# A routed expert layer: one one-hot tile per pair of batches, 64-row scatter matmuls, and gate and value on three PSUM banks

## The edit

The rows of one tile now serve both batches of a pair: rows 0 to 63 mark the tokens of the even batch, rows 64 to 127 those of the odd one, so that there are 8 `flat` and 8 `put` tiles per expert and no filled rows. The turning needs one matmul per pair where it needed two that accumulate. The put-back multiplies rows 0 to 63 and rows 64 to 127 on their own, by 64-row matmuls that alternate between the two halves of the array and write to two banks. The bank for this is taken from gate and value, which now rotate over three banks in place of four.

```diff
-        put = [sp.sb(f"put{i}", [P, S, P], F32R) for i in range(2)]
-        place = [sp.sb(f"place{i}", [P, S]) for i in range(2)]
-        flat = sp.sb("flat", [P, S, P], BF16)
+        put = [sp.sb(f"put{i}", [P, NB, P], F32R) for i in range(2)]
+        place = [sp.sb(f"place{i}", [P, NB]) for i in range(2)]
+        flat = sp.sb("flat", [P, NB, P], BF16)
...
-        p_gate = [sp.ps(f"p_gate{i}", [P, BANK]) for i in range(2)]
-        p_value = [sp.ps(f"p_value{i}", [P, BANK]) for i in range(2)]
+        p_gv = [sp.ps(f"p_gv{i}", [P, BANK]) for i in range(3)]
...
-        p_take, p_put = sp.ps("p_take", [P, BANK]), sp.ps("p_put", [P, BANK])
+        p_take, p_put = sp.ps("p_take", [P, BANK]), sp.ps("p_put", [P, 2, BANK])
+        p_gate = [p_gv[2 * f % 3] for f in range(M1)]
+        p_value = [p_gv[(2 * f + 1) % 3] for f in range(M1)]
...
                 for b in range(4):
-                    mm = accumulate(pe, bank[:, b * P:(b + 1) * P],
-                                    [(flat[:, 2 * (4 * i + b) + odd, :], c["ident_b"][:]) for odd in range(2)])
+                    mm = pe.matmul(bank[:, b * P:(b + 1) * P], flat[:, 4 * i + b, :], c["ident_b"][:],
+                                   start=True, stop=True)
...
             def put_back(e, par, cc, q):
...
-                for odd in range(2):
-                    mm = accumulate(pe, p_put[:, odd * F:(odd + 1) * F],
-                                    [(put[par][:, 2 * (4 * cc + q) + odd, :], y[:, q, :]) for y in (y_hi, y_lo)])
+                for y in (y_hi, y_lo):
+                    for odd in range(2):
+                        rows = slice(CAP * odd, CAP * odd + CAP)
+                        mm = pe.matmul(p_put[:, odd, 0:F], put[par][rows, 4 * cc + q, :], y[rows, q, :],
+                                       start=y is y_hi, stop=y is y_lo)
                 mm.then_inc(put_made, 1)
...
+            def free_bank(n, f, a):
+
+                z = 2 * f + a
+                before, was = (z - 3, n) if z >= 3 else ((6, 7, 5)[z], n - 1)
+                wait(pe, hid_ok if before % 2 else silu_ok, 4 * was + before // 2 + 1)
+
+            def expand(par, cc, n, f, a, bank, made):
+                free_bank(n, f, a)
...
             wide = [P, 4, P]
```

More of the change, by code:

```diff
@@ L1484, in build_router @@
         shifted, exped, steps = sp.sem("shifted"), sp.sem("exped"), sp.sem("steps")
-        none_ok, half_ok = sp.sem("none_ok"), [sp.sem(f"half_ok{i}") for i in range(HALVES)]
+        half_ok = [sp.sem(f"half_ok{i}") for i in range(HALVES)]
         twice_ok, slots_made, slots_ok = sp.sem("twice_ok"), sp.sem("slots_made"), sp.sem("slots_ok")
@@ L1494, in cut_r1 @@
                     pool.tensor_tensor(r1_lo[:], r1[:], r1_hi[:].bitcast(F32), ALU.subtract).then_inc(r1_lo_ok, 1)
-            pool.memset(slot_i[:], -1.0).then_inc(none_ok, 1)
             norm.gpsimd(pool, beside=cut_r1)
@@ L1614, in _ @@
             dve.wait_ge(slots_made, 1)
-            dve.wait_ge(none_ok, 1)
             for odd in range(2):
@@ L1619, in _ @@
                 dve.tensor_copy(slot_w[rows, :, :], src[:, 0, :, odd, :]).then_inc(slots_ok, 1)
-                dve.tensor_copy(slot_i[rows, :, :].rearrange("p (b odd) e -> p b odd e", odd=2)[:, :, odd, :],
-                                src[:, 1, :, odd, :]).then_inc(slots_ok, 1)
+                dve.tensor_copy(slot_i[rows, :, :], src[:, 1, :, odd, :]).then_inc(slots_ok, 1)
     sp.close()
@@ L1638, in build_ffn1 @@
         xn = [keep.sb(f"xn{i}", [P, S, F], BF16) for i in range(3)]
-        slot_i, slot_w = keep.sb("slot_i", [P, S, E1]), keep.sb("slot_w", [P, NB, E1])
+        slot_i, slot_w = keep.sb("slot_i", [P, NB, E1]), keep.sb("slot_w", [P, NB, E1])
         weights = Weights(keep, w12_d, w3_d)
@@ L1700, in build_flat @@
                 pool.sem_inc(put_begun, 1)
-                for s in range(S):
-                    mark(flat[:, s, :], e, par, s, flat_ok)
+                for b in range(NB):
+                    mark(flat[:, b, :], e, par, b, flat_ok)
             def build_put(e, par):
@@ L1706, in build_put @@
                 pool.sem_inc(put_begun, 1)
-                for s in range(S):
-                    if s >= NB and s % 2 == 0 and not (isinstance(e, int) and e < 2):
-                        pool.wait_ge(put_made, 8 * e - 12 + (s - NB) // 2 + 1)
+                for b in range(NB):
+                    if b >= 4 and not (isinstance(e, int) and e < 2):
+                        pool.wait_ge(put_made, 8 * e - 12 + b - 3)
                         pool.sem_inc(put_begun, 1)
-                    mark(put[par][:, s, :], e, par, s, put_ok)
+                    mark(put[par][:, b, :], e, par, b, put_ok)
             def expert(e, par, before, more):
@@ L1725, in turn_put @@
                 n = 2 * e + i
-                pe.wait_ge(flat_ok, S * e + NB * (i + 1))
+                pe.wait_ge(flat_ok, NB * e + 4 * (i + 1))
                 if bank is p_take:
@@ L1747, in put_back @@
                 m = 2 * e + cc
-                pe.wait_ge(put_ok, S * e + NB * (cc + 1))
+                pe.wait_ge(put_ok, NB * e + 4 * (cc + 1))
                 pe.wait_ge(y_lo_ok, 4 * m + q + 1)
                 wait(pe, added, 4 * m + q)
-                for odd in range(2):
-                    mm = accumulate(pe, p_put[:, odd * F:(odd + 1) * F],
-                                    [(put[par][:, 2 * (4 * cc + q) + odd, :], y[:, q, :]) for y in (y_hi, y_lo)])
+                for y in (y_hi, y_lo):
[3 more added lines that the diff above has]
+                                       start=y is y_hi, stop=y is y_lo)
                 mm.then_inc(put_made, 1)
@@ L1760, in put_last @@
                     put_back(e - 1, 1 - par, 1, q)
-            def expand(par, cc, n, f, a, bank, free, made):
-                wait(pe, free, 4 * n + f - 1)
+            def free_bank(n, f, a):
[4 more added lines that the diff above has]
+                free_bank(n, f, a)
                 cols = slice(f * P, (f + 1) * P)
-                accumulate(pe, bank[f % 2][:], [t for k in range(K) for t in three(
+                accumulate(pe, bank[f][:], [t for k in range(K) for t in three(
                     w12_hi[par][:, a, k, cols], w12_lo[par][:, a, k, cols],
@@ L1780, in expert @@
                     for f in range(M1):
-                        expand(par, cc, n, f, 0, p_gate, silu_ok, gate_made)
+                        expand(par, cc, n, f, 0, p_gate, gate_made)
                         if f < 3:
                             put_last(e, par, before, cc, f)
-                        expand(par, cc, n, f, 1, p_value, hid_ok, value_made)
+                        expand(par, cc, n, f, 1, p_value, value_made)
                         if cc == 0 and f % 2:
@@ L1803, in _ @@
             turn_put(0, 0, 0)
-            turn_put(0, 0, 1, bank=p_put)
+            turn_put(0, 0, 1, bank=p_put[:, 0, :])
             take_tiles(0, 0, 0, 0)
-            take_tiles(0, 0, 0, 1, bank=p_value[1])
+            take_tiles(0, 0, 0, 1, bank=p_gv[2])
             run(pe, expert)
@@ L1840, in expert @@
                         wait(act, hid_ok, 4 * n + f - 1)
-                        act.activation(silu[f % 2][:], p_gate[f % 2][:], ACT.Silu).then_inc(silu_ok, 1)
+                        act.activation(silu[f % 2][:], p_gate[f][:], ACT.Silu).then_inc(silu_ok, 1)
                         if f == 1:
@@ L1863, in _ @@
             copy_take(0, 0, 0)
-            copy_take(0, 0, 1, bank=p_put)
+            copy_take(0, 0, 1, bank=p_put[:, 0, :])
             copy_xe(0, 0, 0)
-            copy_xe(0, 0, 1, bank=p_value[1])
+            copy_xe(0, 0, 1, bank=p_gv[2])
             run(act, expert)
@@ L1873, in take_slots @@
                 wait(dve, y_lo_ok, 8 * (e - 1))
-                wait(dve, put_ok, S * (e - 1))
+                wait(dve, put_ok, NB * (e - 1))
                 dve.tensor_copy(weight[par][:].unsqueeze(2), column(slot_w, e)).then_inc(weight_ok, 1)
@@ L1887, in add @@
                 wait(dve, added, 4 * m + q)
-                dve.tensor_tensor(h[:, s:s + 2, :], h[:, s:s + 2, :], p_put[:].rearrange("p (b f) -> p b f", b=2),
-                                  ALU.add).then_inc(added, 1)
+                dve.tensor_tensor(h[:, s:s + 2, :], h[:, s:s + 2, :], p_put[:, :, 0:F], ALU.add).then_inc(added, 1)
             def cut_next(e, more, cc, k):
@@ L1913, in expert @@
                         wait(dve, hid_lo_ok, 4 * n + f - 1)
-                        dve.tensor_tensor(hid[f % 2][:], p_value[f % 2][:], silu[f % 2][:], ALU.mult)\
+                        dve.tensor_tensor(hid[f % 2][:], p_value[f][:], silu[f % 2][:], ALU.mult)\
                             .then_inc(hid_ok, 1)
@@ L1938, in _ @@
             dve.wait_ge(weight_ok, 2)
-            wide = [P, NB, P]
+            wide = [P, 4, P]
             for i in range(2):
-                tiles = slice(NB * i, NB * i + NB)
+                tiles = slice(4 * i, 4 * i + 4)
```

(4 more changed lines are left out.)

## What the kernel has to compute

```python
def _L1_ffn_ref(hidden_states, router_w1, router_w2, w1, w2, w3):
    b, s, d = hidden_states.shape        # here 16, 128, 256
    e = w1.shape[0]                      # 16 experts, DFF = 512
    cap = CAPACITY                       # 64
    router_logits = jax.nn.silu(hidden_states @ router_w1) @ router_w2
    expert_probs = jax.nn.softmax(router_logits.transpose(0, 2, 1), axis=-1)
    expert_weights, token_indices = jax.lax.top_k(expert_probs, cap)
    expert_weights = expert_weights / (expert_weights.sum(-1, keepdims=True) + 1e-09)
    expert_inputs = jax.vmap(lambda h, i: h[i])(hidden_states, token_indices)
    gate = jax.nn.silu(jnp.einsum('becd,edf->becf', expert_inputs, w1))
    value = jnp.einsum('becd,edf->becf', expert_inputs, w2)
    expert_out = jnp.einsum('becf,efd->becd', gate * value, w3)
    weighted = expert_out * expert_weights[..., None]
    def combine(idx, vals):
        return jnp.zeros((s, d), vals.dtype).at[idx.reshape(-1)].add(vals.reshape(-1, d))
    return jax.vmap(combine)(token_indices, weighted)
```

## Baseline

| | |
|---|---|
| time, median of 3 runs | 1728.71 us (1725.17 to 1732.95) |
| span of the profiled execution | 1749.6 us |
| busy over the span: TensorE matmuls | 1624.3 us (93%) |
| busy over the span: VectorE, ScalarE, GpSimd | 1102.4, 716.6, 417.8 us |
| in 1275 to 1320 us, in the expert stage: TensorE | 45.00 of 45 us, granted clock 1.00 |
| in the same 45 us: VectorE, ScalarE, GpSimd | 27.63, 20.11, 21.77 us |

### One profiled run, no edit

The page is one execution under the profiler, slowest core; times in us unless marked ns, Lnnn a source line. Parts: engine busy times, 40 slices in busy tenths (PEclk is TensorE's granted clock), DMA queues, the critical chain, the costliest instruction groups (busy, mean ns, idle before and its releaser), DMA issues. The chain is left out here.

```text
span 1749.6 us, 32276 instructions
## 1 busy us (share of the span) xinstructions
PE 1624.3 (93%) x11630; PEld 1406.8 (80%) x11630; DVE 1102.4 (63%) x2277; ACT 716.6 (41%) x1257; POOL 417.8 (24%) x602
## 2 busy tenths in 40 slices
PE   3799999999799999799999957999999999999997
PEld 2678999988589998578888836888888888888886
DVE  0556777778855556756666685666666666666654
ACT  0234444444355444233344353444444444444442
POOL 6020000000000000400000047445444444555530
PEclk7889999999899999799999978999999999999998
DMA  2110000000100000100000011111111111111101
GB/s 57 33 47 13 7 13 7 0 0 1 38 13 25 24 12 1 44 13 1 1 1 1 1 40 61 37 48 38 36 36 36 36 36 36 36 36 36 36 0 49
DMA packets 14822, 43.18 MB, mean 25 GB/s; under 512 B 3465, under 2 KB 6034, under 8 KB 12562
## 3 DMA queue, kind: packets, MB, share of 16 engines
q1 hardware_dynamic: 13458, 39.95, 7.1%
q0 software_dynamic: 1280, 2.11, 0.4%
HBM read 39.95 MB, written 2.10 MB: 24 GB/s over the span
## 5 line engine op out<-in xcount | busy, mean ns | idle before, releaser
L68 PE MATMUL f_p_y<-f_w_hi,f_hid_hi 128*128 128x256 f32 x800 | 231.1, 289 | 2.3 <-DVE all_h L1028 1.3
L1694 POOL TENSOR_SCALAR f_flat<-all_iota_p,f_place 128x128 bf16<-128x128 f32 x240 | 158.9, 682 | 282.0 <-DVE f_place L1876 282.0
L68 PE MATMUL f_p_y<-f_w_lo,f_hid_hi 128*128 128x256 f32 x800 | 224.5, 281 | 0.0
L68 PE MATMUL f_p_y<-f_w_hi,f_hid_lo 128*128 128x256 f32 x800 | 224.3, 280 | 0.0
L1694 POOL TENSOR_SCALAR f_put<-all_iota_p,f_place 128x128 fp32r<-128x128 f32 x256 | 174.3, 697 | 14.6 <-DVE f_place L1876 14.6
L68 PEld LDWEIGHTS f_p_y<-f_w_hi,f_hid_hi 128*128 128x128 f32 x800 | 151.3, 189 | 7.8 <-issue 2.1
L1846 ACT CAST f_hid_hi<-f_hid 128x512 fp32r<-128x512 f32 x128 | 79.5, 621 | 186.1 <-DVE f_hid L1914 186.0
L68 PEld LDWEIGHTS f_p_y<-f_w_lo,f_hid_hi 128*128 128x128 f32 x800 | 151.3, 189 | 1.2
L68 PEld LDWEIGHTS f_p_y<-f_w_hi,f_hid_lo 128*128 128x128 f32 x800 | 151.1, 189 | 0.0
L1919 DVE TENSOR_TENSOR f_hid_lo<-f_hid,f_hid_hi 128x512 fp32r<-128x512 f32 x128 | 91.7, 717 | 69.2 <-ACT f_hid_hi L1846 66.6
L1914 DVE TENSOR_TENSOR f_hid<-f_p_value,f_silu 128x512 f32<-128x512 f32 x128 | 88.2, 689 | 67.4 <-PE f_p_value L68 67.4
(11 more groups left out here) (313 smaller groups left out, 4511.1 us busy)
## 6 DMA issues: line engine op xcount, KB each, us to landing
f_w<-in_f_w SPq DMA_DIRECT2D x16, 1024.0 KB, 4.8
f_w<-in_f_w SPq DMA_DIRECT2D x16, 512.0 KB, 3.6
f_w_raw<-in_f_w SPq DMA_DIRECT2D x9, 512.0 KB
a_w_raw<-in_a_w SPq DMA_DIRECT2D x8, 256.0 KB
out<-all_h SPq DMA_DIRECT2D x1, 2048.0 KB, 7.5
a_wv<-in_a_wv SPq DMA_DIRECT2D x5, 256.0 KB
a_wo<-in_a_wo SPq DMA_DIRECT2D x1, 1024.0 KB
a_wqk<-in_a_wqk SPq DMA_DIRECT2D x4, 256.0 KB
```

The lines of the kernel that those rows point to most:

```text
L68: mm = pe.matmul(out, lhs, rhs, start=first and n == 0, stop=last and n == len(pairs) - 1)
L1694: pool.tensor_scalar(out, c["iota_p"][:], place[par][:, s:s + 1], None, ALU.is_equal)\
```

## Timing with the edit

Run time went up by 0.79%.

The kernel takes 1742.05 us (median of 4 runs, 1741.82 to 1745.32), against 1728.79 us before. The ratio is 1.0079, with a 95% interval of 1.0055 to 1.0103, so it became slower by about 13 us.

What follows compares the result with a forecast made beforehand. TensorE's matmul time was taken to bound the expert stage: 96 put-backs on the path saving 0.05 us each give 5 us, the smaller first marking and shorter tail perhaps 1 us more, so 1723 us, range 1704 to 1738.

Steps and rivals of the forecast that it cites:

- the forecast counted 96: Expert stage: three put-backs per half expert lie on the path, 96 in all, each saving 0.05 us, together 5 us.
- the size of a change: Put-back: each of two changes between 128-row and 64-row work costs 0.09 us, read from the attention stage.
- 0.23 less 0.18: Each put-back: streaming falls from 0.46 to 0.23 us, less twice 0.09 for the changes, leaving about 0.05 us saved.
- the halves overlap: Put-back: if the two 64-row halves run side by side, it streams in 0.23 us where it took 0.46.
- the way to lose: Put-back: halves not overlapping or weight loads queueing, 96 x 0.18 = 17 us slower, 1746 us; slower by over 0.5%: chance 0.18.
- half of the savings off the path: Transposes and fourth put-back, ahead of the third reduction: what is saved there becomes a wait for VectorE's low part.
- the three banks add no wait: Gate and value banks: three should add no wait, as a bank's reader is a full matmul group ahead.
- the smaller parts of the change: Smaller first marking and shorter tail: may give 1 us more.

## Looking back

### Why the prediction was wrong

The change made the kernel slower by 13 us (1742.05 against 1728.79), where 1723 us was forecast. The main cause is the cost of changing the array from 128-row to 64-row matmuls and back: each put-back makes both changes. With the put-back as two 128-row matmuls, which stream the same columns and never change the array, the stretch from the last matmul ahead of it to the second one behind it takes 0.70 us, and with the 64-row pairs 1.09: 0.39 us for both changes. The overlap saves only 0.23 us of the 0.46 that the four 128-row matmuls of before took. The balance is a loss of 0.16 us on each put-back between gate and value. The trace of the kernel after has 93 of these, which makes 15 us (the forecast counted 96). With the put-back of before alone restored, the kernel took 1724.99 us, and the stretch was 0.93 us as before.

- **What failed: the size of a change.** The forecast took 0.09 us for each of the two changes, from the distance at which the attention stage's first 32-row matmul follows a 512-column one. That was half of one change. The other half comes behind the first matmul of the new kind: in the kernel after, 0.23 us pass from the first 64-row pair to the second, where two pairs later in a row follow at 0.11 to 0.12, and on the way back 0.34 us from the first 128-row matmul to the second, where 0.23 is usual. The sum should have been 0.23 less 0.39 and not 0.23 less 0.18. The trace of before holds this second half at the same place of the attention stage. The eight 32-row matmuls stand in one row there; windows without the first, and without the first two, give the starts of the second and the third:

```profile
802.42 0.94 PE L1231 MATMUL a_p_s<-a_k,a_q_all 32*128 32x128 f32 x7
802.53 0.83 PE L1231 MATMUL a_p_s<-a_k,a_q_all 32*128 32x128 f32 x6
```

  The first starts at 802.21. So 0.21 us pass to the second and 0.11 to the third, and 0.10 us of the price lay behind the first matmul, where the distance of 0.32 us could not hold it. The row of the loader is a sign of it:

```profile
802.21 0.96 PEld L1231 LDWEIGHTS a_p_s<-a_k,a_q_all 32*128 32x128 f32 x8 [0.23 <-issue]
```

  The first weights load at 802.21, which is also the recorded start of the matmul that needs them. A load that is hidden starts one matmul earlier, as that of the put-back of before did (1276.88, for a matmul at 1277.12). The sign is not a price, and not peculiar to a change of rows: ahead of the gathering of before, between 128-row matmuls that change their type from fp32 to bf16, the loader also idles, for 0.27 us, and loads only at the start of the gathering (1282.23).

- **What held: the halves overlap.** A second put-back in 64-row pairs directly behind the first one added 0.23 us, half of the 0.46 of before. The Trainium skill says in "TensorEngine Tiling (Array Packing)", under Tiling Modes, Key Properties, that different tiles can load and multiply in parallel, and that changing the tiling mode drains TensorE. This case's traces agree with the first by these 0.23 us. With the second they agree so far that the 0.39 us are paid once per visit to 64-row work, whether it holds one put-back or two, and that the loader stands idle for 0.36 us before the first 64-row load; the drain itself is in no record.

- **What the prediction named as the way to lose** was halves that do not overlap at 0.09 us per change, for 1746 us. The time came near that, but by another cause: with one change there and back fewer per half expert and the same matmuls, the kernel took 1731.45 us, 10.6 less, where that account allows some 5. That 1746 lay near the measured 1742 was luck.

- **What held: half of the savings off the path.** The halved turning and the fourth put-back stand ahead of the third reduction, which waits for VectorE's low part of the first result. When two 128-row matmuls made the put-back 0.39 us shorter than in the kernel after, TensorE idled 0.27 us at that wait. From the turning to the third reduction 0.98 us passed in the kernel before and 0.97 in the kernel after (1273.34 to 1274.31). So the halved turning bought almost nothing.

- **What held: the three banks add no wait.** With them, and with the put-back of before, the kernel was no slower than before (ratio 0.9979, 0.9961 to 0.9997), and the list of TensorE's waits from 1060 to 1700 us has none of gate or value on a bank, in that kernel or in the kernel after. The gain of that kernel, 0.5 to 7 us by this interval, fits the 1 us put down for the smaller parts of the change; 29 of its half experts took 605.9 us, against 606.6 before.

### What to carry to other kernels

Matmuls on half of the rows pay only where enough of them stand together: here a change there and back cost 0.39 us and a put-back in halves gained 0.23, so one put-back per visit to 64-row work loses 0.16, and two per visit gain about 0.07 (twice 0.23 less 0.39). Count the price of a change from the last matmul ahead of it to the second one behind it, and take the loader's rows, whether the weights load under the matmul before, as a sign of where to look. What a shorter stream saves ahead of a wait that is already tight is not saved.

### What was not expected of the hardware

In the records the two halves of the array did not keep the program's order between them. In the kernel after, the four matmuls of a put-back alternate between the halves. With them in the order high, low in the first half and then high, low in the second, both high parts were recorded from 1239.37 us and both low parts from 1239.60, and the time was that of the alternating order (1745.15 against 1742.05 us, ratios 1.0083 and 1.0079). The Trainium skill says in "TensorE: Matmul & The Clock Gate", Part 3: Packing small matmuls, that matmuls start and end strictly in program order; the starts recorded here differ from that, and the measurement decides for this case. What put them so, the array or a step ahead of it, no run here shows. The order in which matmuls of different halves are issued was therefore of no account here.
